# Delta rule: 32x32 diagonal blocks inverted one per partition on VectorE, ahead of use

## The diff under test

The four levels go. The 32x32 diagonal blocks of one key head (2 value heads, 8 sequences, 8 blocks of 32 tokens: 128 blocks) are laid one per partition and inverted together on VectorE by elimination over the pivots 1 to 30, two elementwise operations each. The work of one head is cut into seven parts, one in each of the first seven steps of the head before it. For this the keys are computed 16 steps ahead, stored in DRAM and loaded again; their Gram blocks go through DRAM into the one-per-partition layout, and inverses and transposed inverses come back through DRAM (ten loads a step). The first 16 steps' keys are computed in pairs ahead of the loop, and the first head's inverse is not overlapped with steps. From `join32` on the matrices are joined as before, but within step j itself, and the order of all engines is new; the loop body holds 8 steps. `scale_gram` runs 4 times a step instead of 8, on twice the elements; the output's sum goes from GpSimd to VectorE, the square sum of the output to a reduction on VectorE, and tokens aren't copied to `xb` any more. `delta_gates` also stores a transposed beta.

```diff
+GROUP = 2 * B * NBLK
+LEAD = 2 * B
+LEADS = STEPS - LEAD
+
+
+def pivots(n, parts):
+
+    cost = [0.34 + 0.0043 * k * (n - 1 - k) for k in range(n)]
+    total, out, done = sum(cost[1:n - 1]), [[] for _ in range(parts)], 0.0
+    for k in range(1, n - 1):
+        out[min(parts - 1, int(done * parts / total))].append(k)
+        done += cost[k]
+    return out
+
+
+def delta_rule(nc, c, w_qv, w_k, w_z, conv_w, w_out, norm_w, lut, index, g_dram, b_dram, k_dram, kk_dram, inv_dram):
...
+            def load_inverses(j, head, seq, u):
+
+
+                if seq == 1:
+                    wait(sp, s["k_stored"], 16 * leads(j - 1))
+                wait(sp, s["z1_done"], j - 1)
+                src = inv_dram[fixed(head)]
+                loads = [(0, q, R[u][BL * q:BL * q + BL, :, BL * q:BL * q + BL]) for q in range(4)]
+                loads += [(0, q, rj[u][BL * q:BL * q + BL, q // 2, :, :]) for q in (1, 3)]
+                loads += [(1, q, tj[u][BL * q:BL * q + BL, q // 2, :, :]) for q in (0, 2)]
+                loads += [(1, q, t2[u][BL * q:BL * q + BL, :, BL * q:BL * q + BL]) for q in (0, 1)]
+                for way, q, to in loads:
+                    sp.dma_start(to, src[way, q, seq].rearrange("n r i -> r n i")).then_inc(rt_loaded[u], 16)
...
+            def store_inverses(head):
+                dst = inv_dram[fixed(head)].rearrange("w q b n r i -> w (q b n) r i")
+                sp.wait_ge(s["inv_done"], head + 1)
+                sp.dma_start(dst[0], rb[:, :, :]).then_inc(s["rt_stored"], 16)
+                sp.wait_ge(s["t_turned"], head + 1)
+                sp.dma_start(dst[1], tb[:, :, :]).then_inc(s["rt_stored"], 16)
+                sp.wait_ge(s["rt_stored"], 32 * (head + 1))
...
+            def join32(g, b, u):
+
+                j = step_of(g, b)
+                half_j = j // 2 if isinstance(g, int) else B // 2 * g + b // 2
+                pe.wait_ge(rt_loaded[u], 160 * (half_j + 1))
+                pe.wait_ge(s["up_done"], 4 * (j + 1))
+                pe.wait_ge(s["zeroed"], 12)
...
+            def body(g, b):
+                j, u = step_of(g, b), b % 2
+                front, lead, levels, out = stages(g, b)
                 if front:
+                    project_qk(g, b)
                 if levels:
+                    join32(g, b, u)
+                if front:
+                    project_v(g, b)
                 if levels:
+                    corner32(j, u)
+                    project_z(g, b, 0)
+                    join64(j, u)
+                    project_z(g, b, 1)
+                    corner64(j, u)
+                if out:
+                    turn_output(j)
                 if levels:
+                    solve0(j, u)
                 if out:
+                    project_out(g, b, 0)
                 if levels:
+                    carry(j, u)
+                if out:
+                    project_out(g, b, 1)
+                if front:
+                    square_sums(j, lead)
                 if levels:
+                    solve1(j, u)
+                    output_of_0(j, u)
+                if lead:
+                    key_gram(j)
+                if front:
+                    gram0(j)
                 if levels:
+                    output_of_1(j, u)
                 if front:
+                    gram1(j)
+                    turn_v(j)
...
+            def turn_inverse(head):
+                act.wait_ge(s["inv_done"], head + 1)
+                f(tb, rb.rearrange("p r i -> p i r"), ACT.Copy).then_inc(s["t_turned"], 1)
...
+            def scale_gram(j, u, tile, h):
+
+                wait(vec, s["o_done"], j)
+                vec.wait_ge(s["dec_done"], 4 * (j + 2))
...
+            def mean_square(j, u):
+
+                vec.wait_ge(s["osq_done"], j + 1)
+                wait(vec, s["orr_done"], j)
+                nc.vector.tensor_reduce(oss[:, :], osq[:, :, :], AX.X, ALU.add).then_inc(s["oss_done"], 1)
...
+            def inverse(g, part):
+
+                n = LINKS * g + (3 + sum(2 * len(x) for x in PARTS[:part]) if part else 0)
+
+                def done(ins):
+                    nonlocal n
+                    n = n + 1
+                    ins.then_inc(s["chain"], 1)
+                    vec.wait_ge(s["chain"], n)
+
+                if part == 0:
+                    vec.wait_ge(s["exp_done"], g + 2)
+                    done(tt(ub, ub, bblk[:, bass.ds(g + 1, 1), :].rearrange("p n r -> p r n")
+                            .to_broadcast([P, BL, BL]), ALU.mult))
+                    vec.wait_ge(s["kkb_loaded"], 32 * (g + 2))
+                    done(tt(ub, ub, kkb, ALU.mult))
+                    vec.wait_ge(s["rt_stored"], 32 * (g + 1))
+                    done(tt(rb, c.ident_blk[:, :, :], ub, ALU.subtract))
+                for k in PARTS[part]:
+                    w = BL - 1 - k
+                    cross = prod[:, 0:k * w].rearrange("p (a t) -> p a t", a=k)
+                    done(tt(cross, rb[:, 0:k, k:k + 1].to_broadcast([P, k, w]),
+                            ub[:, k:k + 1, k + 1:].to_broadcast([P, k, w]), ALU.mult))
+                    ins = tt(rb[:, 0:k, k + 1:], rb[:, 0:k, k + 1:], cross, ALU.subtract)
+                    if k < BL - 2:
+                        done(ins)
+                    else:
+                        ins.then_inc(s["inv_done"], 1)
+
+            def body(g, b):
+                j, u = step_of(g, b), b % 2
+                front, lead, levels, out = stages(g, b)
+                if front:
+                    conv_qk(j, lead)
+                if levels:
+                    turn32(j, u)
+                if front:
+                    conv_v(j, 0)
+                    conv_v(j, 1)
+                    silu_qk(j, lead)
+                    columns(g, b)
+                    for k in range(2, 6):
+                        conv_v(j, k)
+                if levels:
+                    second_tile(j, u)
+                    silu_z(j)
+                if front:
+                    norms(g, b, 1 - u)
                 if out:
+                    accumulate(j, b)
+                if levels:
+                    look_up(j)
                 if front:
+                    scale_gram(j, 1 - u, 0, 0)
+                    scale_gram(j, 1 - u, 0, 1)
+                if front:
+                    scale_gram(j, 1 - u, 1, 0)
+                    scale_gram(j, 1 - u, 1, 1)
+                if b < B - 1 and not (isinstance(g, int) and g + 1 >= HK):
+                    inverse(g, b)
...
+                    mean_square(j, u)
```

More of the change, by code:

```diff
@@ L113, in _ @@
             select(c.cut[:, 0:P], ALU.is_ge, 0, [[1, P]], -1, -1e30)
[L115 to L125, removed]
+            done(nc.gpsimd.memset(c.ident_blk[:, :, :], 0.0))
+            select(c.ident_blk[:, :, :], ALU.not_equal, 0, [[-1, 32], [1, 32]], 0, 1.0)
+            done(nc.gpsimd.memset(c.cut_blk[:, :, :], 0.0))
+            select(c.cut_blk[:, :, :], ALU.is_gt, 0, [[-1, 32], [1, 32]], 0, -1e30)
         inner.close()
@@ L409, in delta_rule @@
         ogT = m.sb("ogT", [P, 4, P])
+        gblk = m.sb("gblk", [P, HK, BL])
+        bblk = m.sb("bblk", [P, HK, BL])
+        kkb, ub, rb, tb = (c.xn[:, 4 * i:4 * i + 4, :].rearrange("p n (a t) -> p (n a) t", t=BL) for i in range(4))
+        prod = m.sb("prod", [P, 256])
+        gcur = m.sb("gcur", [P, BL])
         X0, X1, X2, X3 = (m.ps(f"dx{i}") for i in range(4))
-        LV = [m.ps("dLVA"), m.ps("dLVB")]
         TL = [m.ps("dTLA"), m.ps("dTLB")]
[L414 to L422, removed]
@@ L423, in delta_rule @@
         s = {n: m.sem("d_" + n) for n in names}
+        pair_stored = [m.sem(f"dp_stored{u}") for u in range(2)]
+        rt_loaded = [m.sem(f"d_rt_loaded{u}") for u in range(2)]
+        p = {n: m.sem("dp_" + n) for n in ("proj tap conv tanh silu sq ssum ns rk sc kn gram kgc kk_stored "
+                                           "chain").split()}
         inner = stack.enter_context(ExitStack())
         block = inner.enter_context(nc.Block())
-        def head(j):
-            return j // B
@@ L457, in load_head @@
[L457 to L477, removed]
+            load_decays(0, 0, 0)
+            for i in range(PAIRS):
+                if i == PAIRS // 2 - 2:
+                    sp.wait_ge(p["proj"], PAIRS // 2)
+                    sp.dma_start(wk[:, :, :], w_k[1]).then_inc(s["wk_loaded"], 16)
+                if i == PAIRS // 2:
+                    sp.wait_ge(p["kk_stored"], 16 * 8 * i)
+                    load_blocks(0)
+                sp.wait_ge(p["silu"], i + 1)
+                src = sk[:, 1:3, :] if i % 2 == 0 else vv[:, :, :]
+                for n in range(2):
+                    sp.dma_start(k_dram[2 * i + n], src[:, n, :]).then_inc(pair_stored[i % 2], 16)
+                sp.wait_ge(p["kgc"], 4 * (i + 1))
+                for n in range(2):
+                    store_grams((2 * i + n) // B, (2 * i + n) % B, osc[:, 2 * n:2 * n + 2, :], p["kk_stored"])
@@ L479, in _ @@
+            for b in range(B):
```

(255 more changed lines are left out.)

1083 lines of the change are left out of this document (481 added, 602 removed).

## The program it belongs to

```python
def step(state, inp):
    qt, kt, vt, gt, bt = inp
    state = state * jnp.exp(gt)[..., None, None]
    kv = jnp.einsum('bhk,bhkv->bhv', kt, state)
    delta = (vt - kv) * bt[..., None]
    state = state + jnp.einsum('bhk,bhv->bhkv', kt, delta)
    out = jnp.einsum('bhk,bhkv->bhv', qt, state)
    return (state, out)
```

## The kernel as it stood

| | us |
|---|---|
| median of 3 runs | 4613.43 (4599.71 to 4614.62) |
| the profiled execution, its span | 4602.3 |
| PE busy | 3993.0 (87%) |
| DVE busy | 3696.3 (80%) |
| ACT busy | 2190.1 (48%) |
| POOL busy | 2327.2 (51%) |

### Profiler output for the unedited kernel

How to read it: one execution, slowest core, us unless ns; L and a number is a source line. 1 busy time by engine, 2 the same in 40 slices (tenths; PEclk the granted TensorE clock), 3 DMA queues, 4 the chain that set the end, 5 groups by cost and what they waited for, 6 DMA issues and landing times. The chain is left out here.

```text
span 4602.3 us, 99611 instructions
## 1 busy us (share of the span) xinstructions
PE 3993.0 (87%) x28152; PEld 3272.0 (71%) x28152; DVE 3696.3 (80%) x9177; ACT 2190.1 (48%) x6601; POOL 2327.2 (51%) x2072
## 2 busy tenths in 40 slices
PE   4999999999999999999999999999844628899967
PEld 3787888878878787888878878787733317787733
DVE  4989898898988989898898989989640258999943
ACT  1555555555555555555555555555401113444410
POOL 2566666666666666666666666666423411121200
PEclk7999999999999999999999999999966759999988
DMA  1010101011010001111000010100012520000000
GB/s 60 20 30 25 25 26 27 23 27 30 25 27 25 25 23 27 30 26 26 25 25 23 27 32 25 25 25 25 14 66 64 81 23 32 27 25 27 11 0 19
DMA packets 117249, 132.16 MB, mean 29 GB/s; under 512 B 12586, under 2 KB 106657, under 8 KB 117042
## 3 DMA queue, kind: packets, MB, share of 16 engines
q1 hardware_dynamic: 73938, 85.43, 7.1%
q10 hardware_dynamic: 37120, 35.66, 2.3%
q0 software_dynamic: 6144, 10.52, 1.8%
HBM read 80.95 MB, written 14.94 MB: 21 GB/s over the span
## 5 line engine op out<-in xcount | busy, mean ns | idle before, releaser
L1223 POOL TENSOR_TENSOR cm<-up,level 128x512 f32<-128x512 f32 (+1 forms) x640 | 698.9, 1101 | 123.5 <-DVE up L1063 123.5
L1013 DVE SCALAR_TENSOR_TENSOR cv<-dx,cwj,cv 128x255 f32<-128x255 f32 (+2 forms) x1536 | 688.8, 456 | 9.6 <-ACT cv L768 9.5
L974 DVE STREAM_TRANSPOSE RT<-RT 128x256 f32<-128x256 f32 x1024 | 447.8, 437 | 189.8 <-ACT RT L795 189.7
L494 PE MATMUL dx<-xnT,wp 128*128 (+1 forms) x2048 | 513.7, 394 | 60.6 <-ACT V L839 42.2
L494 PEld LDWEIGHTS dx<-xnT,wp 128*128 128x128 f32 x2048 | 371.7, 191 | 157.3 <-ACT V L839 92.3
L1241 POOL TENSOR_TENSOR y_rows<-y_rows,osum 128x512 f32 (+1 forms) x128 | 162.9, 1272 | 474.1 <-ACT osum L856 474.1
L795 ACT ACTIVATE RT<-dLVA 128x256 f32<-128x256 f32 x512 | 193.3, 378 | 379.7 <-PE dLVA L577 367.1
L577 PE MATMUL dLVA<-W,RT 128*128 128x128 f32 x2048 | 338.9, 288 | 26.6 <-DVE W L997 26.6
L2001 POOL TENSOR_TENSOR qk<-mc,ms 128x512 f32<-128x512 f32 (+1 forms) x96 | 115.8, 1206 | 484.7 <-DVE ms L2070 484.7
L577 PEld LDWEIGHTS dLVA<-W,RT 128*128 128x128 f32 x2048 | 278.6, 191 | 92.8 <-DVE W L997 77.7
L505 PE MATMUL dx<-wz,xb 128*128 128x256 f32 x1024 | 331.1, 405 | 0.0
(11 more groups left out here) (269 smaller groups left out, 10172.5 us busy)
## 6 DMA issues: line engine op xcount, KB each, us to landing
xb<-xnT ACTq DMA_DIRECT2D x128, 256.0 KB, 2.5
grow<-decay_rows SPq DMA_DIRECT2D x128, 256.0 KB, 4.7
wp<-in_w_qkv SPq DMA_DIRECT2D x16, 512.0 KB, 3.2
xs<-xnT SPq DMA_DIRECT2D x32, 256.0 KB, 2.5
wz<-in_w_z SPq DMA_DIRECT2D x16, 256.0 KB, 2.6
wo<-in_w_out SPq DMA_DIRECT2D x16, 256.0 KB, 2.6
wat<-in_w_att SPq DMA_DIRECT2D x4, 768.0 KB, 4.9
wg<-in_w_gate SPq DMA_DIRECT2D x16, 176.0 KB, 2.7
```

The source lines that it names most:

```text
L494: ins = mm(bank[:, (f - f0) * S:(f - f0 + 1) * S], wp[:, k, f, :], c.xnT[:, k, bass.ds(seq(j) * S, S)], start=(k == 0), stop=(k == KT - 1))
L974: nc.vector.transpose(R[u][:, 2 * a:2 * a + 2, :].rearrange("p i t -> p (i t)"), T[u][:, 2 * a:2 * a + 2, :].rearrange("p i t -> p (i t)"))\
L1013: stt(out=cv[:, i, shift:S], in0=bank[:, (i % 2) * S:(i % 2 + 1) * S - shift], scalar=cwj[:, i, TAPS - 1 - shift:TAPS - shift], in1=cv[:, ...
L1223: tt(cm[:, l, pair, :], dg[u][:, pair, :], c.level[:, l + 1:l + 2, :].to_broadcast([P, pair.stop - pair.start, P]), ALU.mult)\
```

## On the chip

Faster: a run takes 6.5% less time than it did.

The changed kernel takes 4310.9 us (median; 4299.94 to 4313.44) against 4611.58 for the kernel before on the same chip: a ratio of 0.9348 (0.9332 to 0.9364), or 300 us less.

What follows compares the result with a forecast made beforehand. VectorE, about 19.5 us plus 1.5 of waits, was to bound steady steps at 21 us. 112 steps save 450 us and the last 16 save 130, less 120 and 80: net 380, so 4,230 us, between 4,050 and 4,450.

Steps and rivals of the forecast that it cites:

- TensorE paces the old step, and the levels are 9 of its 24 us: Old steady step of 25.1 us: TensorE, 24 us, sets the pace; the removed products take some 9, leaving 15.5.
- VectorE would hold 19.5 us a step, TensorE 15.5, and VectorE would set the pace: New steady step: VectorE 14.4 us before the elimination, about 19.5 with it and stretching beside GpSimd; TensorE 15.5.
- 1.5 us of waits a step, 21 us in all: New steady step: 1.5 us of waits added because the joining chain lies within one step, 21 us in all.
- The elimination costs 4 to 5 us a step: On VectorE: 60 small and 3 wide operations, 32 us a head, 4 a step, about 1 more beside GpSimd.
- The store and reload of inverses costs 5 us a head: Before each head's first join: storing and reloading inverses costs 5 us a head, 80 us in the sum.
- The last 16 steps save 8 us each, the prologue costs 120: Last 16 steps save about 8 us each (130); pairs of keys ahead and the first inverse cost 120.
- A chance of 0.11 for slower: Whole kernel: a chance of 0.11 for slower, beside 0.87 for faster and 0.02 for within 0.3%.

## Afterwards

### Why the prediction was right, and which of its steps were not

The main cause: the doubling levels had filled TensorE, which was 96% busy at a granted clock of 1.00, and the change takes them out. With three of the four levels left out of the old kernel on all engines, and nothing in their place, it took 4,008 us instead of 4,608. The changed kernel keeps half of these 601 us, at 4,311 us, and gives the rest to the order of its steps, the elimination, the ends of heads and its prologue.

- *TensorE paces the old step, and the levels are 9 of its 24 us.* The mechanism was right, as far as busy times show it: with three levels out, TensorE was still 92% busy. The size was too large: three levels gave back 4.7 us a step and took 5.3 us of TensorE's busy time, so by that the four hold about 7 us, not 9.
- *VectorE would hold 19.5 us a step, TensorE 15.5, and VectorE would set the pace.* This step failed. Per step of 22.6 us VectorE was busy 15.6 (688 of 1,000 us) and TensorE 18.4 (812 of 1,000, at a granted clock of 0.91). The elimination's operations took 0.33 us, not 0.37, with 0.03 of wait behind each and not 0.1. And I had carried over the lengths that operations had beside GpSimd in the old kernel: the look-up fell from 1,371 to 550 ns and the silu of queries and keys from 1,666 to 997 on average, with GpSimd busy 38% instead of 64%. In the old kernel both ran beside GpSimd's operations, and in the changed one the look-up never did in the stretch read and the silu seldom. The silu took 0.68 us alone and 2.85 beside a GpSimd operation of 2.35. The look-up, with one tile as input, took 1.37 us beside one and 0.55 alone. What makes them longer there, no run shows. What held the step was a chain of waits between TensorE and VectorE: the next step's Gram product stood in TensorE's queue behind an output product that waited for VectorE, and VectorE then waited for the Gram product. With the two Gram products issued earlier, the same work took 4,050 us.
- *1.5 us of waits a step, 21 us in all.* The sum came out near, as steps inside a head took 18.8 to 21.5 us, but by luck, from other parts: 4 us less work on VectorE, and some 7 us in which it was idle instead of 1.5.
- *The elimination costs 4 to 5 us a step.* Its operations take 25.6 us a head in the trace (22 for 60 small ones where they run alone, 3.7 for three wide ones), not 32. Without its pivots the kernel took 4,085 us: only 15 of the 22 us a head, 2 us a step, came back, so the rest had stood in time that VectorE would have waited.
- *The store and reload of inverses costs 5 us a head.* The term was right in kind and mis-sized: from the start of a head's second step to that of the next head's, 8 steps take 181.1 us, and 8 of 20.2 would be 162, so each head's end costs about 19. It is more than the reload. The sync queue was held for 15 us by the late transposed copy, and with the copy earlier the kernel took 4,248 us. At the loop's jump back ScalarE issued nothing for 2.6 us a head, and for 5.5 once the copy was earlier; with the loop also written out, that gap was gone and the kernel took 4,072 us. I had not counted the jump at all. The instruction queues moved 5.0 MB in the changed kernel, 0.55 in the old one and 3.6 with the loop written out. What ScalarE waits for at the jump, no run shows. The elimination's first part, 8.1 us on VectorE with its three wide operations, stands in the first step of a head too, which with the loop written out still took 26.5 to 29.1 us, and in the eighth step the silu beside GpSimd's wide operation keeps VectorE 2.2 us longer. How the 19 us split among these was not separated.
- *The last 16 steps save 8 us each, the prologue costs 120.* They took 18.5 us on average, 6.6 less than before, two starts of a head (34 and 27 us) among them. The first join of the 32x32 blocks stands at 221 us, where the old kernel's first blocks for the levels stood at 101.5: 120 us, as predicted.
- *A chance of 0.11 for slower.* What could have made the kernel slower came in part, a lower granted clock of TensorE: 0.91 where the old kernel had 1.00 (1000 to 2500 us), with output products of 335 ns instead of 275. Constant products in TensorE's waits raised the clock to 0.95 and took 59 us off. The old kernel's trace shows 0.50 in a stretch where TensorE ran nothing (3700 to 3750 us); the changed kernel's loop stayed far above that. TensorE was busy 18.4 us a step, where 15.5 were forecast, and the kernel came out faster.

The sum therefore missed by 81 us (4,230 against 4,311), and stayed in its range, because the forecast had a head's end 14 us too cheap, some 200 us in all, and the steps between, 21 us where 20.2 were measured, about 80 us too dear. That it came so near is in part luck: these errors have opposite signs. What is left is in parts that were not separated.

### What to carry to other kernels

When the fullest engine loses a large part of its work, price the new step by its longest chain across engines, in issue order, and not by the next fullest engine: a cheap product issued ahead of an unrelated wait was worth 261 us here. Look at the rare step as well: what happens once in eight steps (a store behind a late copy, loads queued behind it, the jump of a long loop body, a long first part of the elimination) cost 19 us here each time. The earlier Gram products and the loop written out were not tried together.

### What the runs showed of the hardware

- With the early copy, a loop body of eight steps left ScalarE with nothing issued for 5.5 us at each jump back (44.2 us at 8 jumps), and with no such gap when written out. In the changed kernel itself the gap was 2.6 us (21.0 at 8).
- VectorE's silu of 128x512 with two SBUF inputs took 0.68 us where GpSimd ran nothing beside it, and 2.85 us where it started 0.05 us after the start of a GpSimd operation of 2.35 us.
- Small dependent VectorE operations, each waiting for the one before, started 0.03 to 0.04 us after its end in the trace: 240 elements took 0.41 us, 30 took 0.19.
- TensorE's granted clock was 0.91 in the loop, where the engine waits several times in each step, and 1.00 in the old one; the same 128x128 output products took 275 ns at 1.00 and 335 on average at 0.91.
